# A five-block encoder on one core: another order of the steps in the stage between the two expert layers

## The chip, the core and the metric

The kernel runs on one core of a Trainium2 chip. The metric is the device time of one execution in microseconds (us), from launch to end, as the median of several runs. Inside the profiled execution, times are counted from the first instruction of its span.

## The reference, cut to what matters

The input is 16 images of 256 x 256 in float32, treated as 16 sequences of 256 tokens with 256 features. Five blocks follow one another, each with a residual and a layer norm: a wavelet block with attention, a mixture of 8 experts with two chosen per token, a "quantum" block (cumulative products of cosines, two layer norms of its own and a small feed-forward part), and a second mixture of 8 experts with one chosen per token. The change lies in the stage that computes the third block and the routing of the fourth:

```python
h = _layernorm(h + ffn(h))                      # end of the first expert layer
attn_out = cumprod(cos(h per head of 16))       # 16 heads of 16
x1 = layer_norm(h + attn_out, gamma1, beta1)
q = cumprod(cos(x1[..., :16]))
y = relu(q @ w1.T + b1) @ w2.T + b2             # 16 -> 1024 -> 256
h = _layernorm(h + layer_norm(x1 + y, gamma2, beta2))
logits = h @ wg;  top1 = argmax(logits)
rank = cumsum(one_hot(top1))[top1] - 1          # place in the chosen expert's buffer
```

## The kernel before, in words

The program has four stages: `attention`, `experts`, `middle` and `last_experts`. Semaphores `quiet0` to `quiet2` stand between them, so a stage starts when all engines have left the one before it. The change is in `middle` alone.

`middle` goes over 16 images of 256 tokens, each image held as two tiles of 128 tokens (a 128 x 512 float32 operand). Its work on one image is cut into steps, and each step has an instruction group on one or more engines. By engine:

- SyncE: `load` (the two expert outputs of the image, `ya` and `yb`, lines 1405 and 1406) and `prep` (weights of the last stage).
- VectorE (DVE): `A1` adds `ya` and `yb` (line 1712) and takes mean and variance. `SC` is the cumulative product (1732), the residual add (1734) and the variance of the result. `XQ` is eight small instructions that make the angles of q from x1 (1743 to 1750). `RTa` and `RTb` reduce the angles of h (1718, 1725). `SQa`, `SQb` make q's products (1757, 1762). `R2` takes the variance of the feed-forward result from PSUM. `B2` makes the block's output and its variance (1776, 1785). `D` finds the best expert from the logits (1796 to 1806), `R` the rank and the row to write to (1811 to 1817). Variances are always lines 1695, 1698 and 1705.
- GpSimd (POOL): `root0` to `root3` take the inverse square root of a variance (1438, 1440 or 1442, 1443). `h2b` and `x1g` are one 128 x 512 add and one multiply, with SBUF operands on both sides (1457, 1450). `scatter` writes an image's rows to their experts with two indirect DMAs (1463, 1466).
- ScalarE (ACT): `h2`, `x1`, `h3` apply a normalisation (1579), `tn`, `sin`, `qsin` belong to the angles and cosines, `qc`, `qT`, `T` copy out or split operands, `F1` is the ReLU (1654).
- TensorE (PE): `qT` (transposes, 1502), `F1` (8 matmuls, 1511), `F2` (2 x 10 matmuls, 1520 to 1527, the second layer with the residual and the bias added in PSUM), `T` (transposes 1537 and the logits 1545), `rk` (five matmuls that count ranks, 1551 to 1555).

The chain of one image is: load, A1, root0, h2, tn, RTa, RTb, sin, SC, root1, x1, XQ, qsin, SQa, qc, SQb, qT, F1, F2, R2, root2, B2, root3, h3, T, D, rk, R, scatter. h2b and x1g hang beside it: h2b is wanted by B2, x1g by F2.

Each engine runs its steps strictly in the order in which they are written. That order is one list, `STEPS`, gone through once per turn by every engine (`turns`, line 1389), and each step has a letter that says which image it works on in this turn. Before, A1, root0 and h2 work one image ahead (`n1`), the angles, SC and root1 on the turn's own image (`n`), x1, XQ, q, F1, F2, h2b and x1g one behind (`m`), R2, root2 and B2 two (`f`), root3, h3 and T three (`p`), and D, rk, R and scatter four (`q`). A turn that has all its images is called full here. Buffers: `ya`, `yb` and `h2b` have three, `h2`, `h3` and `x1g` two, and `sum_`, `sum2`, `x1`, `xq` one.

Of the kernel before, what the change touches and what calls it, by code (L numbers as in the profile page):

```python
# [16 lines left out]
IMAGES, SEQ, D = 16, 256, 256  # L17
# [7 lines left out]
F0, F1, FA = 512, 1024, 1024  # L25
# [72 lines left out]
def tower(nc, a, out):  # L98
# [20 lines left out]
    with ctx:  # L119
# [60 lines left out]
        with nc.Block() as block:  # L180
            used = attention(nc, block, a, s, zones("_a"), ctx0, load_weights, lambda sp, e: load_bias(sp, 0, bias0, e, s["b_in0"]), h0_d, rows0_d, ident, before, ones, iota8, cnt,
                             lane, tile_no, ones8, sends0, minus_half)
            experts(nc, block, s, ctx, used, zone0, weights0, bias0, load_fixed, rows0_d, y0_d, cnt, ident, iota8, lane, tile_no, ones8)
            ctx0.close()
            middle(nc, block, a, s, ctx, zone_m, fixed_weights, load_weights, lambda sp, e: load_bias(sp, 1, bias1, e, s["w_in1"][e]), y0_d, rows1_d, ident, before, ones, iota8, cnt, away1, rank1, minus_half)
            last_experts(nc, block, s, ctx, zone1, weights1, bias1, load_weights, load_bias, rows1_d, gate1_d, out, cnt, rank1, away1,
                         ident, iota8, lane, tile_no, ones8, minus_half)
# [52 lines left out]
def attention(nc, block, a, s, zone, sems, load_weights, load_bias, h0_d, rows0_d, ident, before, ones, iota8, cnt, lane, tile_no, ones8, sends0,  # L240
# [17 lines left out]
    with ExitStack() as psum:  # L258
# [69 lines left out]
        def head(k, j):  # L328
            return 8 * (j // 2) + 2 * k + j % 2

        STEPS = [("weights", "o"), ("shift_1", "t"), ("tsum", "n2"), ("av_3", "p"),
# [11 lines left out]

        AHEAD = {"n2": 0, "f": -1, "n": -2, "t": -3, "p": -4, "o": -5}

        def turns(run):

            for turn in range(IMAGES + 5):
                for step, who in STEPS:
                    name, _, k = step.partition("_")  # L350
                    i = turn + AHEAD[who]
                    if name in run and 0 <= i < IMAGES:
# [972 lines left out]
def middle(nc, block, a, s, ctx, zone, fixed_weights, load_weights, load_bias, y0_d, rows1_d, ident, before, ones, iota8, cnt,  # L1325
# [17 lines left out]
    with ExitStack() as psum:  # L1343
# [5 lines left out]
        h2 = [sb(f"h2_{u}", [P, TPI, D]) for u in range(2)]  # L1349
        token = sb("token", [P, TILES, 4], I32)  # L1350
        sb = zone["free"]
        h3 = [sb(f"h3_{u}", [P, TPI, WIDE_ROW]) for u in range(2)]
# [8 lines left out]
        h2b = [sb(f"h2b_{u}", [P, TPI, D]) for u in range(RING)]  # L1361
# [3 lines left out]
        x1 = sb("x1_", [P, TPI, D])  # L1365
        x1g = [sb(f"x1g{u}", [P, TPI, D]) for u in range(2)]
        qstack = sb("qstack", [P, TPI, QS], F32R)
        qT = sb("qT", [QS, SEQ], F32R)
# [5 lines left out]
        both, rk, prod = (sb("both1", [P, TPI, E], BF16), sb("rk1", [P, TPI, E]), sb("prod1", [P, TPI, E]))  # L1374
# [3 lines left out]
        q = {n: sem("m_" + n) for n in names}  # L1378
# [1 line left out]
        y_in = [sem(f"m_y_in{u}") for u in range(RING)]  # L1380
        rows_out = [s["rows_out1"], s["rows_out1_odd"]]

        STEPS = [("x1", "m"), ("tn", "n"), ("root3", "p"), ("XQ", "m"), ("RTa", "n"), ("qsin", "m"), ("D", "q"), ("h2b", "m"), ("SQa", "m"),
# [3 lines left out]
        AHEAD = {"n2": 2, "n1": 1, "n": 0, "m": -1, "f": -2, "p": -3, "q": -4}  # L1387

        def turns(run):

            for turn in range(-2, IMAGES + 4):
                for step, who in STEPS:
                    i = turn + AHEAD[who]
                    if step in run and 0 <= i < IMAGES:
                        run[step](i)
# [4 lines left out]
        @block.sync  # L1400
        def _(sp):
            def load(i):
                if i >= RING:
                    sp.wait_ge(q["sum_ok"], i - RING + 1)
                sp.dma_start(ya[i % RING][:], y_v[0, i]).then_inc(y_in[i % RING], 16)
                sp.dma_start(yb[i % RING][:], y_v[1, i]).then_inc(y_in[i % RING], 16)

            def prefetch(i):
                if i in (2, 4, 6, 8):
                    load_weights(sp, 1, i // 2 - 1)  # L1410
                if i in (10, 12):
                    load_bias(sp, i // 2 - 5)

            def later(i):
                if i >= RING:
                    load(i)

            sp.wait_ge(s["quiet1"], 4)
            load(0)
            sp.wait_ge(y_in[0], 32)  # L1420
            load(1)
            load(2)
            turns({"load": later, "prep": prefetch})
            sp.sem_inc(s["quiet2"], 1)

        @block.gpsimd
        def _(pool):
# [32 lines left out]
            def scatter(i):  # L1460
# [4 lines left out]
                for t in range(TPI):  # L1465
                    pool.indirect_dma_start(out=rows1_d, out_offset=bass.IndirectOffsetOnAxis(ap=row_i[i % 2][:, t, :], axis=0),
                                            in_=h3[i % 2][:, t, :].bitcast(I32), in_offset=None).then_inc(rows_out[i % 2], 16)

            turns({"root0": lambda i: root(i, 0),
                   "root1": lambda i: root(i, 1), "root2": lambda i: root(i, 2), "root3": lambda i: root(i, 3),  # L1470
                   "x1g": x1g_, "h2b": h2b_, "scatter": scatter})
# [3 lines left out]
        def _(pe):  # L1475
# [73 lines left out]
            def rk_(i):  # L1549
# [5 lines left out]
                nc.tensor.matmul(bank[7][:, 2 * E:3 * E], ones[:], both[:, 1], start=False, stop=True).then_inc(q["rk_ps"], 1)  # L1555

            turns({"qT": qT_, "F1": F1, "F2": F2, "T": T, "rk": rk_})
            nc.tensor.drain().then_inc(s["quiet2"], 1)

# [552 lines left out]
```

## Time and profile before

| | us |
|---|---|
| runs | 1459.07, 1467.62, 1469.88 |
| median | 1467.62 |
| the profiled execution | 1459.07 |
| its span, first to last instruction | 1457.1 |
| mean granted TensorE clock, share of 2.4 GHz | 0.908 |
| `middle`, from its first A1 to the end of its last indirect DMA | 824.9 to 1123.7 |
| `last_experts`, from there to the end | 1123.7 to 1457.1 |

The profiled execution is the fastest of the three. 2.0 us of its time lie outside the span. A timeline row reads: start, duration, engine, line, operation, what is written from what is read, and in brackets the idle time of the engine ahead of it with what ended it. PEld is TensorE's weight load, which runs beside its matmuls. A window row reads: from and to, length, the busy time of PE, PEld, DVE, ACT and POOL with their instruction counts, the mean granted TensorE clock (1.00 is 2.4 GHz, 0.50 is 1.2 GHz), the DMA share and GB/s.

### The profile page before, as it was taken

Reading aid. Unit: us, or ns where it says so; the run is one execution under the profiler, and the core shown is the slowest. Engines: PE = TensorE matmul, PEld = TensorE weight load, DVE = VectorE, ACT = ScalarE, POOL = GpSimd, SP = SyncE. Lnnn points to the kernel's source line nnn. Section 1 sums busy time; section 2 is a strip of 40 time slices with the busy share of each in tenths; the row PEclk is TensorE's granted clock in tenths of the full one; section 3 lists DMA queues with packets and bytes.
Section 4 is the critical chain, followed back from the end, with each engine's and each line's share of the span. In section 5 each row is a group of like instructions: output and inputs, shape, how many; then the busy total and the mean of one; then the engine's idle time right before and its main releaser. Section 6 shows DMA issues by size and latency. Waiting matters only on the chain. (4 is left out here: it accounts for less than half of the span.)

```text
span 1457.1 us, 23635 instructions
## 1 busy us (share of the span) xinstructions
PE 1249.6 (86%) x6856; PEld 891.0 (61%) x6856; DVE 951.5 (65%) x2759; ACT 529.5 (36%) x999; POOL 716.4 (49%) x912
## 2 busy tenths in 40 slices
PE   1379888889998679999999478999984999999997
PEld 0256556566675446666666357777773576767665
DVE  6667978977887355555555579999975344444443
ACT  1125455455665312222222366666651211111111
POOL 6664285282321245544444256666664354454543
PEclk9879899898999779999999778778886899999999
DMA  6557485476775514111121323321000920110000
GB/s 176 79 74 139 76 113 136 72 112 143 147 152 115 175 62 111 65 62 61 65 65 46 126 95 122 107 66 48 15 16 33 330 67 29 33 33 28 27 18 12
DMA packets 88714, 125.79 MB, mean 86 GB/s; under 512 B 17728, under 2 KB 71630, under 8 KB 87632
## 3 DMA queue, kind: packets, MB, share of 16 engines
q1 hardware_dynamic: 68800, 84.61, 26.0%
q0 software_dynamic: 16416, 38.46, 8.6%
q10 hardware_dynamic: 3376, 1.22, 0.4%
q8 instruction: 61, 1.00, 0.3%
q14 instruction: 61, 0.50, 0.1%
HBM read 70.71 MB, written 31.01 MB: 70 GB/s over the span
## 5 line engine op out<-in xcount | busy, mean ns | idle before, releaser
L1009 DVE TENSOR_REDUCE top_a_a<-s_bank 128x4 f32<-128x1024 f32 x128 | 155.7, 1216 | 36.0 <-PE s_bank L659 34.7
L1970 PE MATMUL ebank<-w,exT 128*128 x312 | 143.3, 603 | 0.7 <-ACT exT L2016 0.7
L570 POOL DMA_INDIRECT rows_d<-h_a,row_i_a x64 | 63.6, 993 | 161.5 <-DVE row_i_a L1094 146.6
L1981 PE MATMUL ebank<-w,ehT 128*128 x624 | 141.2, 379 | 0.9 <-ACT ehT L2024 0.9
L1527 PE MATMUL mbank<-w2T_m,fhT_m 128*128 128x256 f32 x512 | 140.8, 437 | 0.0
L838 ACT ACTIVATE prob_a<-s_bank 128x1024 f32<-128x1024 f32 x128 | 130.9, 1023 | 19.9 <-PE s_bank L680 18.2
L1207 PE MATMUL ebank<-w,exT 128*128 x284 | 135.5, 600 | 0.6 <-ACT exT L1254 0.6
L1219 PE MATMUL ebank<-w,ehT 128*128 x568 | 134.5, 380 | 0.8 <-ACT ehT L1260 0.8
L1164 POOL DMA_INDIRECT ex<-rows_d,tile_row x71 | 72.3, 1019 | 124.2 <-DVE ey L1292 109.1
L1527 PEld LDWEIGHTS mbank<-w2T_m,fhT_m 128*128 128x128 f32 x512 | 117.5, 230 | 22.4
L1981 PEld LDWEIGHTS ebank<-w,ehT 128*128 128x128 f32 x624 | 115.6, 190 | 15.7 <-issue 1.6
L1299 DVE TENSOR_TENSOR eh<-ebank,b 128x512 f32<-128x512 f32 x71 | 49.1, 691 | 96.6 <-PE ebank L1207 96.6
L1219 PEld LDWEIGHTS ebank<-w,ehT 128*128 128x128 f32 x568 | 102.5, 190 | 12.5 <-issue 1.5
L2054 DVE TENSOR_TENSOR eh<-ebank,b 128x512 f32<-128x512 f32 x78 | 54.0, 692 | 78.1 <-PE ebank L1970 78.1
L1970 PEld LDWEIGHTS ebank<-w,exT 128*128 128x128 f32 x312 | 57.3, 194 | 58.7 <-issue 58.7
L2024 ACT ACTIVATE ehT<-ebank 128x512 f32<-128x512 f32 x78 | 42.3, 595 | 138.7 <-PE ebank L1991 138.7
L1260 ACT ACTIVATE ehT<-ebank 128x512 f32<-128x512 f32 x71 | 42.4, 597 | 131.5 <-PE ebank L1229 131.5
L1169 POOL DMA_INDIRECT y_d<-ey,sent_to x71 | 72.6, 1022 | 34.8 <-issue 20.4
L659 PE MATMUL s_bank<-ks_a,qs_a 48*128 48x256 f32 x512 | 65.1, 335 | 22.1 <-DVE top_a_a L1009 21.9
L2063 DVE TENSOR_TENSOR ey<-ebank,b 128x256 f32<-128x256 f32 x39 | 16.5, 424 | 94.6 <-PE ebank L1981 94.6
L1438 POOL TENSOR_SCALAR rstd_m_m<-moments_m_m 128x2 f32<-128x2 f32 x64 | 26.0, 406 | 102.8 <-DVE minus_m_m L1705 74.5
L1919 POOL TENSOR_SCALAR erstd<-emoments 128x1 f32<-128x1 f32 x39 | 9.0, 231 | 136.7 <-DVE emoments L2077 136.7
(350 smaller groups left out, 2727.6 us busy)
## 6 DMA issues: line engine op xcount, KB each, us to landing
w<-in_L_ffn_W SPq DMA_DIRECT2D x16, 1024.0 KB, 10.4
qs_a<-parts_q_a SPq DMA_DIRECT2D x96, 128.0 KB
ks_a<-parts_k_a SPq DMA_DIRECT2D x96, 128.0 KB
w<-in_L_ffn_w SPq DMA_DIRECT2D x16, 512.0 KB, 6.3
image_a<-in_x SPq DMA_DIRECT2D x4, 1024.0 KB, 8.4
ya_m<-y_d SPq DMA_DIRECT2D x16, 256.0 KB, 2.8
yb_m<-y_d SPq DMA_DIRECT2D x16, 256.0 KB, 3.2
b<-in_L_ffn_b SPq DMA_DIRECT2D x8, 512.0 KB, 8.9
```

The costliest lines, as they stand in the source:

```text
L570: pool.indirect_dma_start(out=rows0_d, out_offset=bass.IndirectOffsetOnAxis(ap=row_i[i % 2][:, t, k:k + 1], axis=0), in_=h1[i % 2][:, t, : ...
L659: last = nc.tensor.matmul(s1_bank[:, g, t * SEQ:(t + 1) * SEQ], qs[i % RING][rows, j, t * P:(t + 1) * P], ks[i % RING][rows, j, :], start= ...
L838: nc.scalar.activation(prob[:, j % 4].rearrange("p g t s -> p (g t s)"), s2_bank[:].rearrange("p g s -> p (g s)"), ACT.Exp, scale=HD ** -0 ...
L1009: nc.vector.tensor_reduce(top[:, j].rearrange("p g t -> p (g t)"), s1_bank[:].rearrange("p g (t s) -> p (g t) s", t=TPI), axis=AX, op=ALU. ...
L1164: pool.indirect_dma_start(out=x[j % XR][:].bitcast(I32), out_offset=None, in_=rows_d, bounds_check=E * SLOTS - 1, oob_is_err=False, in_off ...
L1169: pool.indirect_dma_start(out=y_d, out_offset=bass.IndirectOffsetOnAxis(ap=sent_to[j % YR][:], axis=0), in_=y[j % YR][:], in_offset=None, ...
L1207: last = nc.tensor.matmul(bank[1 + j % 2][:], xT[j % 2][:, ch, :], w[:, bass.ds(e, 1), width * ch:width * (ch + 1)].rearrange("p a f -> p ...
L1219: last = nc.tensor.matmul(bank[4 + j % 2][:, 0:D], hT[j % 2][:, f, :], w[:, bass.ds(e, 1), at:at + D].rearrange("p a d -> p (a d)"), start ...
L1527: last = nc.tensor.matmul(b[:, t * D:(t + 1) * D], hT[:, f, t * P:(t + 1) * P], w2T[:, f, :], start=False, stop=f == FC - 1)
L1970: last = nc.tensor.matmul(bank[1 + n % 2][:], xT[j % 2][:, ch, :], w[:, bass.ds(e, 1), at:at + 512].rearrange("p a f -> p (a f)"), start=c ...
L1981: last = nc.tensor.matmul(bank[4 + j % 2][:, 0:D], hT[j % 2][:, f, :], w[:, bass.ds(e, 1), at:at + D].rearrange("p a d -> p (a d)"), start ...
L2054: nc.vector.tensor_tensor(h[n % HR][:], bank[1 + n % 2][:], b[:, bass.ds(e, 1), at:at + 512].rearrange("p a f -> p (a f)"), ALU.add).then_ ...
```

## The change

The list of steps is written anew, the letter `n1` and `q` are dropped, and the loop has one turn less at its end.

```diff
-        STEPS = [("x1", "m"), ("tn", "n"), ("root3", "p"), ("XQ", "m"), ("RTa", "n"), ("qsin", "m"), ("D", "q"), ("h2b", "m"), ("SQa", "m"),
...
+        STEPS = [("load", "n2"), ("A1", "n"), ("root0", "n"), ("SC", "m"), ("h2", "n"), ("root1", "m"), ("x1", "m"), ("h2b", "n"), ("tn", "n"),
...
-        AHEAD = {"n2": 2, "n1": 1, "n": 0, "m": -1, "f": -2, "p": -3, "q": -4}
+        AHEAD = {"n2": 2, "n": 0, "m": -1, "f": -2, "p": -3}
...
-            for turn in range(-2, IMAGES + 4):
+            for turn in range(-2, IMAGES + 3):
```

A1, root0 and h2 now work on the turn's own image, SC and root1 on the image one behind, h2b on the turn's own, root3 and h3 two behind, and T, D, rk, R and scatter three behind. No instruction is added or removed on any engine: each has as many rows as before.

On VectorE, in a full turn, this stands from SC onward before. The names: `prods_m` to `minus_m_m` after `sum_m` are SC, `z_m` to the next `minus_m_m` are B2, `xq_m` is the start of XQ, `lg_m` to `both_m` are D.

```order
 L1732 SCALAR_TENSOR_TENSOR prods_m<-cosv_m,cos_first_m 128x512
 L1734 TENSOR_TENSOR sum_m<-prods_m,h_0_m 128x512
 L1695 BN_STATS stats_m_m<-sum_m 128x6 x2
 L1698 BN_AGGR moments_m_m<-stats_m_m 128x2 x2
 L1705 TENSOR_SCALAR minus_m_m<-moments_m_m 128x2
 L1776 SCALAR_TENSOR_TENSOR z_m<-mbank,moments_m_m,a_gamma_m 128x256 x2
 L1785 SCALAR_TENSOR_TENSOR r_m<-z_m,rstd_m_m,h2b_m 128x256 x2
 L1695 BN_STATS stats_m_m<-r_m 128x6 x2
 L1698 BN_AGGR moments_m_m<-stats_m_m 128x2 x2
 L1705 TENSOR_SCALAR minus_m_m<-moments_m_m 128x2
 L1743 TENSOR_TENSOR xq_m<-x__m,a_gamma_m 128x32
 L1744 TENSOR_TENSOR xq_m<-xq_m,a_beta_m 128x32
```

The same place on VectorE after the change:

```order
 L1732 SCALAR_TENSOR_TENSOR prods_m<-cosv_m,cos_first_m 128x512
 L1734 TENSOR_TENSOR sum_m<-prods_m,h_0_m 128x512
 L1695 BN_STATS stats_m_m<-sum_m 128x6 x2
 L1698 BN_AGGR moments_m_m<-stats_m_m 128x2 x2
 L1705 TENSOR_SCALAR minus_m_m<-moments_m_m 128x2
 L1743 TENSOR_TENSOR xq_m<-x__m,a_gamma_m 128x32
 L1744 TENSOR_TENSOR xq_m<-xq_m,a_beta_m 128x32
```

B2 no longer stands between SC and XQ. It has gone to the turn's end, behind D and ahead of R, and A1 opens the next turn.

On GpSimd, one full turn before, from root0 (first row) over root2, root1, scatter and root3 to h2b and x1g:

```order
 L1438 TENSOR_SCALAR rstd_m_m<-moments_m_m 128x2
 L1440 TENSOR_TENSOR rstd_m_m<-rstd_m_m,minus_half 128x2
 L1438 TENSOR_SCALAR rstd_m_m<-moments_m_m 128x2
 L1442 TENSOR_TENSOR rstd_m_m<-rstd_m_m,minus_half 128x2
 L1443 TENSOR_TENSOR off_m_m<-minus_m_m,rstd_m_m 128x2
 L1463 COPY h_0_m<-token_m 128x2x4
 L1466 DMA rows_d<-h_0_m,row_i_m 33792x260 x2
 L1438 TENSOR_SCALAR rstd_m_m<-moments_m_m 128x2
 L1442 TENSOR_TENSOR rstd_m_m<-rstd_m_m,minus_half 128x2
 L1443 TENSOR_TENSOR off_m_m<-minus_m_m,rstd_m_m 128x2
 L1457 TENSOR_TENSOR h2b_m<-h_0_m,a_beta_m 128x512
 L1450 TENSOR_TENSOR x1g_m<-x__m,a_gamma_m 128x512
```

After the change, from scatter over root0 and root1 to h2b and x1g:

```order
 L1463 COPY h_0_m<-token_m 128x2x4
 L1466 DMA rows_d<-h_0_m,row_i_m 33792x260 x2
 L1438 TENSOR_SCALAR rstd_m_m<-moments_m_m 128x2
 L1442 TENSOR_TENSOR rstd_m_m<-rstd_m_m,minus_half 128x2
 L1443 TENSOR_TENSOR off_m_m<-minus_m_m,rstd_m_m 128x2
 L1438 TENSOR_SCALAR rstd_m_m<-moments_m_m 128x2
 L1442 TENSOR_TENSOR rstd_m_m<-rstd_m_m,minus_half 128x2
 L1443 TENSOR_TENSOR off_m_m<-minus_m_m,rstd_m_m 128x2
 L1457 TENSOR_TENSOR h2b_m<-h_0_m,a_beta_m 128x512
 L1450 TENSOR_TENSOR x1g_m<-x__m,a_gamma_m 128x512
```

Before, h2b and x1g follow root3, and in VectorE's order D stands at that time. Now they follow root1, which is fed by SC. The scatter stands at a turn's end, ahead of the next turn's root0.

## Rows read from the trace of the kernel before

**Rows 1.** Windows: busy time of each engine over the turns with an A1
```profile
857.50:1054.88 197.38, 179.60 (x773) 143.27 (x772) 181.59 (x618) 120.78 (x263) 128.97 (x186) 0.82 0.21 69
```
**Rows 2.** Timeline, VectorE, the first instruction of A1 in two turns
```profile
938.45 0.68 DVE L1712 TENSOR_TENSOR sum__m<-ya_m,yb_m 128x512 f32<-128x512 f32 x1
...
955.02 0.68 DVE L1712 TENSOR_TENSOR sum__m<-ya_m,yb_m 128x512 f32<-128x512 f32 x1
```
**Rows 3.** Timeline, VectorE, first instructions of R2, SC, B2, XQ, D and SQa
```profile
941.25 0.76 DVE L1695 BATCH_NORM_STATS2 stats_m_m<-mbank 128x6 f32<-128x256 f32 x2
...
942.21 1.19 DVE L1732 TENSOR_TENSOR_SCAN prods_m<-cosv_m,cos_first_m 128x512 f32<-128x512 f32 x1
...
945.42 0.88 DVE L1776 SCALAR_TENSOR_TENSOR z_m<-mbank,moments_m_m,a_gamma_m 128x256 f32<-128x256 f32 x2
...
948.56 0.19 DVE L1743 TENSOR_TENSOR xq_m<-x__m,a_gamma_m 128x32 f32<-128x32 f32 x1
...
950.83 0.17 DVE L1796 COPY lg_m<-mbank 128x16 f32<-128x16 f32 x1
...
954.21 0.21 DVE L1757 TENSOR_TENSOR_SCAN q_run_m<-q_cos_m,q_first_m 128x32 f32<-128x32 f32 x1
```
**Rows 4.** Timeline, GpSimd's h2b beside the last two instructions of D
```profile
951.76 1.27 POOL L1457 TENSOR_TENSOR h2b_m<-h_m,a_beta_m 128x512 f32<-128x512 f32 x1
951.78 1.28 DVE L1805 CAST idx_f_m<-where_m 128x2 f32<-128x2 uint32 x1
...
953.09 1.19 DVE L1806 TENSOR_TENSOR both_m<-iota,idx_f_m 128x16 bf16<-128x16 f32 x1
```
**Rows 5.** Timeline, the end of D beside a root, near the stage's end
```profile
1095.49 0.72 POOL L1442 TENSOR_TENSOR rstd_m_m<-rstd_m_m,minus_half 128x2 f32<-128x2 f32 x1
...
1095.95 0.17 DVE L1805 CAST idx_f_m<-where_m 128x2 f32<-128x2 uint32 x1
1096.16 0.17 DVE L1806 TENSOR_TENSOR both_m<-iota,idx_f_m 128x16 bf16<-128x16 f32 x1
```
**Rows 6.** Timeline, the third turn with an A1: SC's end, x1, XQ, x1g
```profile
850.38 0.17 DVE L1705 TENSOR_SCALAR minus_m_m<-moments_m_m 128x2 f32<-128x2 f32 x1
...
852.02 1.09 ACT L1579 ACTIVATE x__m<-sum_m,off_m_m,rstd_m_m 128x256 f32<-128x256 f32 x2 [0.25 <-POOL off_m_m L1443]
...
853.14 0.19 DVE L1743 TENSOR_TENSOR xq_m<-x__m,a_gamma_m 128x32 f32<-128x32 f32 x1 [2.59 <-ACT x__m L1579]
853.19 1.28 POOL L1450 TENSOR_TENSOR x1g_m<-x__m,a_gamma_m 128x512 f32<-128x512 f32 x1
853.37 1.14 DVE L1744 TENSOR_TENSOR xq_m<-xq_m,a_beta_m 128x32 f32<-128x32 f32 x1
```
**Rows 7.** TensorE in a full turn: F1's start, a window within F2, rk behind F2
```profile
941.77 0.71 PE L1511 MATMUL mbank<-qT_m,wq_m 80*128 80x256 f32 x4
...
943.20:949.40 6.20, 6.20 (x16) 4.85 (x17) 5.63 (x20) 4.54 (x9) 4.57 (x8) 0.51 0.22 56
...
951.03 0.38 PE L1520 MATMUL mbank<-shift_hl_m,ones_rm_m 33*128 33x256 f32 x1
...
955.33 0.17 PE L1551 MATMUL mbank<-both_m,before 128*128 128x8 bf16 x1
```
**Rows 8.** Timeline, fill and tail of the stage
```profile
845.46 0.68 DVE L1712 TENSOR_TENSOR sum__m<-ya_m,yb_m 128x512 f32<-128x512 f32 x1
...
860.73 0.76 DVE L1695 BATCH_NORM_STATS2 stats_m_m<-mbank 128x6 f32<-128x256 f32 x2 [1.27 <-PE mbank L1527]
...
1091.86 0.88 DVE L1776 SCALAR_TENSOR_TENSOR z_m<-mbank,moments_m_m,a_gamma_m 128x256 f32<-128x256 f32 x2 [1.14 <-POOL rstd_m_m L1440]
...
1105.02 0.17 PE L1551 MATMUL mbank<-both_m,before 128*128 128x8 bf16 x1
...
1106.47 1.06 PE L1545 MATMUL mbank<-wg_m,h3T_m 128*128 128x8 f32 x8 [0.69 <-ACT h3T_m L1660]
...
1120.56 0.16 DVE L1817 SCALAR_TENSOR_TENSOR row_i_m<-idx_f_m,rank 128x2 int32<-128x2 f32 x1
```

6 rows, old and new, of the table STEPS are left out of this document.

## The prediction, made before the changed kernel ran

> **What bounds the kernel now.** I read the windows first, to see which engine is busy where the change acts. Over the turns that start with an A1, 857.5 to 1054.88, VectorE is busy 181.6 of 197.4 us, TensorE 179.6, GpSimd 129.0 and ScalarE 120.8 [rows 1]. Two engines are near full, so the question is which of them the other waits for. The list of waits answers it: from 920 to 1054 VectorE has no wait at all on another engine, while TensorE waits for h3T and for the ReLU. VectorE sets the turn. The first instruction of A1 stands at 938.45 and at 955.02, so a full turn is 16.57 us [rows 2].
>
> The timeline shows what fills it. R2 takes 1.0 us (941.25 to 942.21), SC 3.2, B2 3.1, D 3.4 [rows 3]. D is odd: its last two instructions work on 2 and 16 elements a partition and take 1.28 and 1.19 us, and the first ends just as h2b on GpSimd ends [rows 4]. Where no such GpSimd instruction runs they take 0.17 us each [rows 5]. So 1.11 + 1.02 = 2.1 us of every full turn are VectorE held up behind h2b and x1g. Counted as busy, they are a wait. Without them VectorE has 14.4 us of work in a turn, and every other step follows the one before without a gap, because B2 stands between SC and XQ.
>
> **The change part by part.** No instruction comes or goes, so all terms are waits.
>
> First, the hold-up in D goes: h2b and x1g now follow root1, long before D. What stands beside D is root2, and beside a root D's last two took 0.17 us each [rows 5]. That is 2.1 us less a turn, to 14.4.
>
> Second, B2 leaves the place between SC and XQ. XQ needs x1, which needs root1, which needs SC's variance, and VectorE now has nothing to do meanwhile. The trace has this very case, in the early turns that have no B2 yet: SC's last instruction starts at 850.38 and XQ at 853.14, with 2.59 us of idle time that ends with x1 on ScalarE [rows 6]. That is 2.6 us more, to 17.0.
>
> Third, the hold-up comes back in XQ. h2b and x1g run right behind root1. h2b falls into VectorE's idle time and costs nothing. x1g starts at the same moment as XQ, since both wait for x1: at 853.19 against 853.14. XQ's first instruction gets through in 0.19 us, the second takes 1.14 us and ends when x1g does [rows 6]. That is 0.95 us more, to 17.95.
>
> Fourth, small ones. The scatter stands ahead of root0 on GpSimd; by my estimate root3, its copy and its two DMA issues last until 3.7 us into the turn. root0 then ends late enough that h2, which ScalarE runs ahead of x1, pushes x1 by about 0.2 us. D needs the logits: F2 of the previous turn ends some 10.0 us into the turn, T with its copy and logits takes 2.5 us as in the tail (rk starts at 1105.02, the logits end at 1107.53) [rows 8], but its copy on ScalarE queues behind qsin, so D starts about 0.15 us late. Together 0.35 us, to 18.3 us. Both have zero as their lower end. As upper ends I take 0.7 for the first (root0 and root1 one behind the other behind the scatter) and 1.0 for the second. B2 waits for root2, 1.14 us after R2 where nothing lies between [rows 8]; now SQb and D lie between, some 1.4 us, so it costs nothing. Without D that would be 1.1 us. R waits for rk, which waits for D, and B2 covers it. The DMAs of load have two turns of lead, the scatter's landing is wanted a turn later than before.
>
> TensorE in the new turn: F1 starts when rk is through, 14.7 us into the turn; F1 and F2 take 13.6 us (941.77 to 955.33) [rows 7], so F2 ends at 28.3, which is 10.0 in the next turn. R2 wants it at 12. So TensorE has about 2 us of slack towards R2 and almost none towards the logits.
>
> **Fill and tail.** Up to 845.46, the third A1, the order of steps on VectorE is nearly the same as before, so that time stands [rows 8]. The turn from there now holds R2, SQb and B2 of image 0 too. F2 of image 0 ends at 860.7, as before, and VectorE waits for it [rows 8]. R2 1.0, the uncovered root2 1.1 and B2 3.1 follow: the next A1 is at 866.0. Then come thirteen full turns (3 to 15): 13 x 18.3 = 237.9, to 1103.9. In turn 16 F1 of the last image starts after about 14.0 us (F2 of image 14 to 10.0, T 2.4, D 1.3, rk 0.3), and F1 with F2 takes 13.6: TensorE is through at 1131.5. Before, the last F2 ended at 1105.0 and the last row index was made at 1120.7, 15.7 us later [rows 8]. That tail stays, plus 0.3 us because D of image 14 now stands ahead of B2 of image 15: 1147.6. Against 1120.7 the stage ends 26.9 us later. The two turns fewer are in this already: they shorten nothing, as the turns at the ends are chains of waits.
>
> The last stage starts when the middle one is done and has its own bound, matmuls back to back. It moves as a block. So the profiled execution of 1459.07 us (span 1457.1) would take 1486.0. It is 8.55 us below the median of 1467.62; set on the median, 1494.5.
>
> **Where the Trainium skill says otherwise.** The clean pair in D ran beside a root: GpSimd's 0.72 us instruction lasts until 1096.21, and the cast that starts at 1095.95 took 0.17 us [rows 5]. A hold-up for the whole GpSimd instruction, as with h2b, did not happen there. The Trainium skill, "SBUF — State Buffer", section "Who interferes with whom", says that the shared port pair is an exclusive lock which is held for the whole instruction, whoever comes first. By that rule root3 would hold up the next turn's A1 add and root2 the end of D, an estimate of 0.4 us a turn, and the sum would be 1499.7. I go by the row, where the small root costs nothing.
>
> **The rivals.**
>
> *TensorE becomes the bound.* Within F2 the granted clock is 0.51, that is 1.2 GHz, from 943.2 to 949.4, after a stretch with little matmul work, and F2's second half at 2.4 GHz takes 4.3 us (951.03 to 955.33) against 6.9 for the first [rows 7]. Before, F2's end and the next F1 lie 3.0 us apart (955.33 to 941.77 + 16.57); in the new order 4.7. If all of F2 then ran at 1.2 GHz it would take 2.6 us more. The loop F1 13.6 + 2.6, T and logits 2.5, D 1.3, rk 0.3 is 20.3 us, 2.0 us above my turn, and the time 1494.5 + 26 = 1520.5. Against it: the clock is low for 6 of 16.6 us already, and the low stretch can as well fall on the time when TensorE waits. The Trainium skill, "TensorE: Matmul & The Clock Gate", section "Why this matters for your kernels", warns of idle gaps between bursts of matmuls, which bring the clock back to half. Chance 0.10.
>
> *The hold-up doesn't fall on XQ.* If x1g comes a little later than XQ's instructions, or they slip through, the third term goes: 13 x 0.95 = 12.4 us less, 1482.1. For it: start times lie 0.05 us apart. Against it: two early turns of before show the hold-up, the same each time. Chance 0.10.
>
> *The shorter pipeline wins.* Not slower than before needs a turn of 18.3 - 26.9/13 = 16.2 us. That takes one thing: that XQ finds x1 ready. Then terms two and three go (x1g would be done too or wait behind), the turn is 14.45 + 0.35 = 14.8 by VectorE and is set by TensorE's loop. That loop is at least 13.6 + 2.5 - 0.7 (the idle part ahead of the logits) = 15.4 us, so the time would be 1494.5 - 13 x 2.9 = 1456.8. It decides at x1's start: root1 takes about 1.5 us behind SC, x1 1.09 us, and the idle 2.59 us of [rows 6] would have to shrink below 0.5. Nothing between SC and XQ in the new order gives it that. Chance 0.04.
>
> *The change doesn't order what it says.* Turn length as before because both orders meet the same bound (TensorE's loop): 1467.6. Against it stands that VectorE, not TensorE, is without waits. Chance 0.04.
>
> **How the numbers follow.** The forecast has 0.72: a turn of 17.95 to 18.9, so 1490 to 1502, and the runs of before lie up to 8.6 us apart. The range takes in the second rival (1482) and most of the first: 1479 to 1516. A measurement of this kernel tells about 1%, 14.7 us, from no change. Slower by over 1% are the forecast, the TensorE rival and about half of the second rival's lower edge: 0.91. Within 1%: 0.05. Faster: 0.04.
>
> **What would show it.** In the profile after: A1 to A1 18.3 us in the full turns; XQ's first instruction with 2.5 to 2.8 us idle, ended by x1; the second at 1.14 us; D's last two at 0.17 us; the last row index near 1147.6 and the last stage unchanged at 333 us. If VectorE waits at lg (line 1796) or R2 for TensorE by over 1 us a turn, the first rival holds. If XQ does not wait, the prediction is wrong at its main term.

## The result, and the profile after

The changed kernel takes 1489.39 us in the median of 5 runs (1488.09 to 1491.39), the kernel before 1467.62 beside it. The ratio is 1.0163, with an interval of 1.0138 to 1.0187: slower by 1.6%. The forecast was 1494.5, with a range of 1479 to 1516. The profile shows a further execution, of 1496.9 us.

The first view is again the timeline of VectorE, here over one full turn (start, duration, engine, line, operation; in brackets the idle time ahead and what ended it):

```profile
952.72 0.69 DVE L1712 TENSOR_TENSOR sum__m<-ya_m,yb_m 128x512 f32<-128x512 f32 x1
...
957.65 0.17 DVE L1705 TENSOR_SCALAR minus_m_m<-moments_m_m 128x2 f32<-128x2 f32 x1
960.41 0.19 DVE L1743 TENSOR_TENSOR xq_m<-x__m,a_gamma_m 128x32 f32<-128x32 f32 x1 [2.59 <-ACT x__m L1579]
960.64 1.15 DVE L1744 TENSOR_TENSOR xq_m<-xq_m,a_beta_m 128x32 f32<-128x32 f32 x1
...
965.55 0.17 DVE L1796 COPY lg_m<-mbank 128x16 f32<-128x16 f32 x1
...
966.32 0.15 DVE L1803 TENSOR_TENSOR away<-lg_m,best_m 128x16 f32<-128x16 f32 x1
966.51 0.17 DVE L1805 CAST idx_f_m<-where_m 128x2 f32<-128x2 uint32 x1
966.71 0.18 DVE L1806 TENSOR_TENSOR both_m<-iota,idx_f_m 128x16 bf16<-128x16 f32 x1
966.90 0.88 DVE L1776 SCALAR_TENSOR_TENSOR z_m<-mbank,moments_m_m,a_gamma_m 128x256 f32<-128x256 f32 x2
...
970.98 0.69 DVE L1712 TENSOR_TENSOR sum__m<-ya_m,yb_m 128x512 f32<-128x512 f32 x1
```

The turn is 970.98 - 952.72 = 18.26 us, against 16.57 [rows 2]. SC's last instruction is over at 957.82, and XQ starts at 960.41 after 2.59 us of idle time that x1 ends: the same number as in the early turns of before [rows 6]. XQ's second instruction takes 1.15 us. D's last two, which took 1.28 and 1.19 us [rows 4], take 0.17 and 0.18.

The list of waits from 870 to 1110 (total us, times, longest) says that this is so in every turn. VectorE's only other waits there are two in the fill, 3.1 us at R2 of the first image and 1.1 us at its B2. In the full turns of before, from 920 to 1054, VectorE had none at all:

```profile
DVE xq_m L1743 <- ACT x__m L1579: 33.7, 13, 2.6
...
PE mbank L1551 <- DVE both_m L1806: 10.2, 12, 1.1
```

The windows over the twelve turns from 879.43 give their mean, 219.59 / 12 = 18.30 us, and the busy time (PE, PEld, DVE, ACT, POOL, then the granted clock):

```profile
879.43:1099.02 219.59, 188.41 (x782) 148.09 (x782) 173.76 (x638) 121.03 (x264) 114.51 (x191) 0.78 0.22 73
```

VectorE is busy 173.76 / 12 = 14.5 us a turn, of which 1.0 is XQ's hold-up. Before, it was 181.59 of 197.38 us [rows 1]. TensorE now has 31.2 / 12 = 2.6 us a turn without work, against 17.8 / 12 = 1.5 [rows 1].

GpSimd's timeline shows what runs beside XQ and beside D, and why XQ starts when it does:

```profile
955.31 1.28 POOL L1466 DMA_INDIRECT rows_d<-h_m,row_i_m  x1 [0.30 <-issue]
956.62 0.24 POOL L1438 TENSOR_SCALAR rstd_m_m<-moments_m_m 128x2 f32<-128x2 f32 x1
...
959.00 0.20 POOL L1443 TENSOR_TENSOR off_m_m<-minus_m_m,rstd_m_m 128x2 f32<-128x2 f32 x1
959.22 1.27 POOL L1457 TENSOR_TENSOR h2b_m<-h_m,a_beta_m 128x512 f32<-128x512 f32 x1
960.46 1.29 POOL L1450 TENSOR_TENSOR x1g_m<-x__m,a_gamma_m 128x512 f32<-128x512 f32 x1
...
965.90 0.71 POOL L1440 TENSOR_TENSOR rstd_m_m<-rstd_m_m,minus_half 128x2 f32<-128x2 f32 x1
```

The scatter's second issue lasts until 956.59, and root0 and root1 follow it without a gap; root1's last row ends at 959.20 and x1 runs from 959.29 on ScalarE. XQ stands 7.69 us behind A1, as in the early turn of before, where no scatter stood ahead (845.46 to 853.14, 7.68) [rows 6, 8]. Root1 starts 0.26 us behind the start of SC's last instruction in both (957.91 and 957.65; 850.64 and 850.38). So GpSimd's queue is through with root0 just in time: it has become a second path to x1, as long as VectorE's.

On TensorE, these are the windows with granted clock over one turn's F1, F2's first half and its second, and F1's first row in this turn and in the next:

```profile
967.10:971.30 4.20, 3.94 (x16) 3.02 (x15) 3.70 (x15) 2.18 (x4) 0.93 (x2) 0.50 0.03 6
971.30:977.32 6.02, 6.02 (x17) 4.62 (x15) 4.54 (x13) 2.09 (x4) 5.06 (x10) 0.58 0.43 134
977.32:981.62 4.30, 4.30 (x20) 3.66 (x20) 2.70 (x9) 2.72 (x6) 2.66 (x3) 1.00 0.00 0
```
```profile
967.10 1.20 PE L1511 MATMUL mbank<-qT_m,wq_m 80*128 80x256 f32 x4
...
985.54 0.71 PE L1511 MATMUL mbank<-qT_m,wq_m 80*128 80x256 f32 x4
```

In this turn they take 14.5 us (967.10 to 981.62) against 13.6 in the turn of [rows 7]. The second half is unchanged at 4.30 us and at 2.4 GHz. F1 already runs at 1.2 GHz. TensorE had stood idle for 0.86 us just ahead, waiting for D's both_m; the granted clock is 0.51 over this stretch (966.05 to 966.95) and 1.00 over the microsecond before it, with qT in it. But this is the longest such turn. In the next one F1 starts at 2.4 GHz again, as in [rows 7]. From F1's first matmul to the end of F2's last, images 3 to 14 take 13.2 to 14.7 us here, 13.8 in the mean, and 12.5 to 14.4 us before, 13.5 in the mean. The mean granted clock gives, by an estimate (twice what it lacks to 1.00, times the turn), about 8 us of each turn at 1.2 GHz (0.78 of 18.30 us), against about 6 (0.82 of 197.38 / 12 = 16.45 us) [rows 1].

Fill and tail on VectorE's timeline:

```profile
859.17 0.68 DVE L1712 TENSOR_TENSOR sum__m<-ya_m,yb_m 128x512 f32<-128x512 f32 x1
...
874.10 0.76 DVE L1695 BATCH_NORM_STATS2 stats_m_m<-mbank 128x6 f32<-128x256 f32 x2 [3.10 <-PE mbank L1527]
...
1159.49 0.16 DVE L1817 SCALAR_TENSOR_TENSOR row_i_m<-idx_f_m,rank 128x2 int32<-128x2 f32 x1
```

From the stage's first A1 to its last row index it is 1159.49 - 838.29 = 321.2 us, against 1120.56 - 824.91 = 295.65 before: 25.6 us more. Below, this span is called the stage's length. The rest behind it is the same within 1 us (335.7 and 336.5). The stages ahead of it, which the change leaves alone, took 13.4 us longer in this one profiled execution (838.29 against 824.91). In the profiled executions of the kernels below, which share them, they took from 825.8 to 833.6 us, so they vary by themselves, and the whole span of a single profile says little. Stage lengths and turns are therefore compared below beside the medians.

### The profile page after: what moved, and what is told of

It reads as the page before. It is cut to its first block, busy times and chain, and to the rows that moved or that the text cites. A ratio compares the mean times of both kernels' runs of the same rounds, so it can differ in the third digit from the quotient of the medians.

```text
span 1495.2 us, 23635 instructions
## 1 busy us (share of the span) xinstructions
PE 1268.4 (85%) x6856; PEld 902.0 (60%) x6856; DVE 941.1 (63%) x2759; ACT 529.3 (35%) x999; POOL 696.5 (47%) x912
## 3 DMA queue, kind: packets, MB, share of 16 engines
q1 hardware_dynamic: 68800, 84.61, 25.6%
## 4 chain that ended last, share of the span: by engine, by line
PE 57%; DVE 20%; POOL 11%; issue 6%; ACT 2%; DMA 2%; SPq 1%; DVEq 0%; another core or an unknown queue 0%; POOLq 0%; ACTq 0%
PE ebank L1970 9%; PE ebank L1981 9%; PE ebank L1207 8%; PE ebank L1219 8%; PE bank L636 3%; DVE top_a_a L1009 3%; DVE product_a L894 2%; PE ebank L1991 2%; PE av_bank L692 2%; PE ebank L1229 2%; POOL rows_d L1466 2%; POOL rstd_m_m L1442 2%; PE s_bank L659 2%; PE mbank L1527 2%; PE s_bank L680 2%
## 5 line engine op out<-in xcount | busy, mean ns | idle before, releaser
L659 PE MATMUL s_bank<-ks_a,qs_a 48*128 48x256 f32 x512 | 65.4, 336 | 23.4 <-DVE top_a_a L1009 19.2
L1438 POOL TENSOR_SCALAR rstd_m_m<-moments_m_m 128x2 f32<-128x2 f32 x64 | 16.4, 256 | 145.6 <-DVE minus_m_m L1705 77.5
L692 PE MATMUL av_bank<-prob_a,vx_a 128*32 128x256 f32 x1024 | 75.0, 414 | 0.4 <-ACT heads_a L845 0.2
```

Source lines behind the costliest of these rows:

```text
L659: last = nc.tensor.matmul(s1_bank[:, g, t * SEQ:(t + 1) * SEQ], qs[i % RING][rows, j, t * P:(t + 1) * P], ks[i % RING][rows, j, :], start= ...
L692: last = nc.tensor.matmul(av_bank[32 * j:32 * j + 32, 0:SEQ], vx[i % RING][:, t, head(k, j), :], prob[:, (2 * k + j % 2) % 4, j // 2, t, : ...
```

## The experiments

The theory: the turn is the sum along VectorE's row. It lost D's hold-up and gained the idle time ahead of XQ and XQ's own hold-up. The rival: the turn is set by a loop over several engines (F2, T, logits, D, rk, the next F1), and the wait at XQ is only where slack shows. Each experiment puts one of these right and looks for what it gives back. Where an edit adds lines, the line numbers behind it are one to three higher.

**XQ's hold-up alone.** x1g is made to wait until VectorE has finished RTb, so that it runs beside R2:

```
 def x1g(i):
+    pool.wait_ge(q["arg_ok"], min(i + 2, IMAGES))
```

> The changed order with one wait added on GpSimd: x1g starts only when RTb is done, so it runs beside R2, whose operands come from PSUM. The hold-up of XQ goes (second instruction 0.19 us) and, other than behind root2, D should not be held up. VectorE alone would then have a turn of 17.3 us. The loop that the first runs showed (F1, F2, T with copy and logits, D, rk, F1 again), 18.05 us with B2 between SC and XQ, lies above that. Expected: turn 17.8 to 18.1, ratio 1.011 to 1.015. Rival (VectorE alone decides): turn 17.3, ratio 1.008.

Measured: 1483.07 us, ratio 1.0127 (1.011 to 1.0144), the stage 313.9 us long (7.3 less than after), the turn 17.59 in most turns. The timeline, VectorE and GpSimd:

```profile
969.85 0.19 DVE L1744 TENSOR_TENSOR xq_m<-x__m,a_gamma_m 128x32 f32<-128x32 f32 x1 [2.59 <-ACT x__m L1580]
970.08 0.19 DVE L1745 TENSOR_TENSOR xq_m<-xq_m,a_beta_m 128x32 f32<-128x32 f32 x1
...
973.91 0.50 DVE L1763 TENSOR_TENSOR qstack_m<-q_run_m,qstack_m 128x32 fp32r<-128x32 f32 x1
```
```profile
973.09 1.26 POOL L1451 TENSOR_TENSOR x1g_m<-x__m,a_gamma_m 128x512 f32<-128x512 f32 x1 [3.17 <-DVE arg_m L1726]
```

XQ's second row falls from 1.15 to 0.19 us and SQb's rises from 0.16 to 0.50 us, as it meets x1g's end. The turn should lose 0.96 - 0.34 = 0.62 us; it lost 0.67. The two rows of R2 beside x1g kept their time (0.74 and 0.25). So the third term is real and is a stall of VectorE. The 2.59 us ahead of XQ are untouched.

**The same with rk behind F1** on every engine's list, to see if D and rk, which stand ahead of F1, hold the turn:

```
-... ("qT", "m"), ("rk", "p"), ("B2", "f"), ("root3", "f"), ("R", "p"), ("F1", "m"), ("h3", "f"), ...
+... ("qT", "m"), ("B2", "f"), ("root3", "f"), ("R", "p"), ("F1", "m"), ("rk", "p"), ("h3", "f"), ...
```

> As the kernel before it, and rk stands behind F1 on TensorE, so F1 no longer waits for D. That opens the TensorE loop: F1 and F2 13.3 to 14.5 us, T 2.5, qT and its copy 0.8, so 16.6 to 17.8; VectorE 17.3. Expected turn 17.3 to 17.6, ratio 1.004 to 1.009, clearly under the run without the move. If D's place ahead of F1 plays no part, both runs are the same.

Measured: 1482.85 us, ratio 1.0126 (1.0111 to 1.014), turn 17.59, stage 313.2. A gain was expected and nothing moved: in this kernel TensorE's wait for both_m is slack.

**The other cure for XQ's hold-up.** x1g goes behind root2, with no wait added:

```
-... ("R2", "f"), ("x1g", "m"), ("qc", "m"), ("SQb", "m"), ("sin", "n"), ("prep", "n"), ("root2", "f"), ("D", "p"), ...
+... ("R2", "f"), ("qc", "m"), ("SQb", "m"), ("sin", "n"), ("prep", "n"), ("root2", "f"), ("x1g", "m"), ("D", "p"), ...
```

> The changed order with one edit: x1g stands behind root2 on GpSimd, so it no longer runs beside XQ. If the hold-up of XQ is GpSimd's x1g, XQ's second instruction falls from 1.15 to 0.19 us, B2's r (two SBUF inputs) is held up by about 0.3 us instead, and VectorE alone would have a turn of 17.6 us: 8 us less than the changed kernel (1481, ratio 1.010). If the loop through TensorE, D and rk lies just under 18.26 us, less comes out: a turn of about 17.8 and a gain of 4 to 6 us. If the hold-up is something else, the second instruction stays at 1.15 us and the time at 1489.

Measured: 1496.65 us, ratio 1.0206 (1.0183 to 1.023), the stage 325.8 us long: slower than after, a miss. On VectorE's timeline XQ is clean, and D is hit. Then TensorE's rk:

```profile
975.95 0.19 DVE L1744 TENSOR_TENSOR xq_m<-xq_m,a_beta_m 128x32 f32<-128x32 f32 x1
...
981.06 1.16 DVE L1806 TENSOR_TENSOR both_m<-iota,idx_f_m 128x16 bf16<-128x16 f32 x1
```
```profile
982.27 0.19 PE L1551 MATMUL mbank<-both_m,before 128*128 128x8 bf16 x1 [1.85 <-DVE both_m L1806]
```

x1g (980.93 to 982.19) runs beside D's last instruction. The same 1 us now delays both_m, and with it rk and F1, while TensorE stands idle for 1.85 us instead of 0.86. Turns are 18.2 and 18.7 by turns, where the same hold-up in XQ left them at 18.26, and from 900 to 1050 VectorE waits three times for the logits, up to 0.7 us. So where a stall falls decides its price. That it is paid by way of rk and F1 is read from these waits; rk behind F1 was not tried on this kernel. In other turns x1g meets L1803, `away` (0.71 us), the instruction that takes 0.15 us beside root2 in after.

**Fill the idle time.** B2, root3 and h3 go one turn later, so that B2 of the image before stands between SC and XQ again:

```
-... ("x1", "m"), ("h2b", "n"), ("tn", "n"), ("XQ", "m"), ("qsin", "m"), ("T", "p"), ...
+... ("x1", "m"), ("B2", "p"), ("h2b", "n"), ("tn", "n"), ("XQ", "m"), ("qsin", "m"), ("root3", "p"), ("h3", "p"), ("T", "p"), ...
```

> The changed order with one edit: B2 (with root3 and h3) is done one turn later and stands between SC and XQ again, as before. Theory A (VectorE alone sets the turn; the idle 2.59 us ahead of XQ is a pure loss): B2's 3.1 us fill it, XQ has no idle time, the turn falls from 18.26 to about 15.7 us plus some hold-up by GpSimd, the time by about 25 us, to or below the kernel before (ratio 0.99 to 1.00). Theory B (a second loop lies just under it: F1 and F2 13.3 to 14.5 us, T and logits 2.5, D 1.3, rk 0.3, because D, rk and F1 now follow T in the same turn): XQ's idle time goes as well, but the turn stays at 17.5 to 18 us with VectorE waiting for the logits at D instead; the time falls by 4 to 9 us only, ratio 1.009 to 1.013.

Measured: 1489.47 us, ratio 1.0158 (1.0133 to 1.0182), above both expectations and the same as after, and a stage of 321.3 us. The idle time ahead of XQ is gone, and the list of waits (900 to 1050) shows what took its place:

```profile
DVE qstack_m L1762 <- ACT qstack_m L1641: 6.7, 9, 1.0
DVE lg_m L1796 <- PE mbank L1545: 5.9, 8, 1.0
DVE rk_m L1811 <- PE mbank L1555: 3.1, 8, 0.4
...
PE mbank L1551 <- DVE both_m L1806: 9.0, 8, 1.2
```

VectorE now waits for qc, for the logits and for rk, TensorE for D and for h3. As it waits for the logits in nearly every turn behind its wait for qc, the logits come last. B2, root3, h3, T, logits, D, rk and F1 stand in one turn one behind the other, a loop of 18.05 us. So the rival is right about this order: with B2 between SC and XQ, root3, h3 and T have to follow in the same turn, and the loop binds at nearly the same length. This is read from the waits; no edit opened this loop. In the kernel before, T works on an image whose B2 ran a turn earlier, and with that lead B2 can stand there for nothing.

**The kernel before with B2 alone moved** behind D, root3 behind it:

```
-... ("tn", "n"), ("root3", "p"), ("XQ", "m"), ("RTa", "n"), ("qsin", "m"), ("D", "q"), ("h2b", "m"), ... ("F2", "m"), ("B2", "f"), ("h2", "n1")]
+... ("tn", "n"), ("XQ", "m"), ("RTa", "n"), ("qsin", "m"), ("D", "q"), ("B2", "p"), ("root3", "p"), ("h2b", "m"), ... ("F2", "m"), ("h2", "n1")]
```

> The order before with one part of the change alone: B2 (with root3) leaves the place between SC and XQ and stands behind D. Theory: XQ gets 2.6 us of idle time as in the changed kernel; h2b and x1g follow root3, so they leave D (its last two instructions fall to 0.17 us each) and hold up SQa, RTb or A1 instead, 1 to 2 us. Turn 18.1 to 19.0, time 1467.6 + 13 x (1.5 to 2.4) = 1487 to 1499, ratio 1.013 to 1.021: this one part makes the whole loss. Rival (VectorE has slack in the order before, TensorE's loop of about 16.5 us sets it): a part of the 2.6 us is absorbed, ratio under 1.008.

Measured: 1525.34 us, ratio 1.0411 (1.0386 to 1.0436), turns of 20.7 to 21.05, well beyond what was expected. The waits from 900 to 1050 name a second cost of the same size:

```profile
DVE qstack_m L1762 <- ACT qstack_m L1641: 21.0, 8, 2.6
DVE xq_m L1743 <- ACT x__m L1579: 18.1, 7, 2.6
```

The first is not x1's. In ScalarE's order qc, which SQb needs, stands behind h3, and h3 waits for root3, which now comes late. So h3 was put behind SQb as well:

```
-... ("h3", "p"), ("qc", "m"), ("RTb", "n"), ("sin", "n"), ("prep", "n"), ("SQb", "m"), ("rk", "q"), ...
+... ("qc", "m"), ("RTb", "n"), ("sin", "n"), ("prep", "n"), ("SQb", "m"), ("h3", "p"), ("rk", "q"), ...
```

> The order before with B2 and root3 behind D, and h3 behind sin on ScalarE, so that qc no longer queues behind h3. In the run with B2 behind D alone VectorE had two waits of 2.6 us a turn, one at XQ for x1 and one at SQb for qc. Theory: the second goes, the first stays; turn 14.45 + 2.6 + 1.1 to 2.1 of hold-up = 18.2 to 19.1 us, ratio 1.014 to 1.023, near the changed kernel. If the first wait is not B2's place but comes with the other, both go and the turn is under 17 us.

Measured: 1499.03 us, ratio 1.0225 (1.0196 to 1.0254), turns of 18.85 and 19.2. VectorE waits at XQ, and beside that up to 0.5 us in four turns within B2. Its timeline:

```profile
942.42 1.00 DVE L1705 TENSOR_SCALAR minus_m_m<-moments_m_m 128x2 f32<-128x2 f32 x1
...
943.61 1.04 DVE L1814 TENSOR_TENSOR prod_m<-both_m,rk_m 128x16 f32<-128x16 bf16 x1
...
951.88 0.19 DVE L1743 TENSOR_TENSOR xq_m<-x__m,a_gamma_m 128x32 f32<-128x32 f32 x1 [2.59 <-ACT x__m L1579]
...
955.30 0.17 DVE L1806 TENSOR_TENSOR both_m<-iota,idx_f_m 128x16 bf16<-128x16 f32 x1
```

h2b and x1g (942.13 to 944.62) now hold up one instruction of A1 and one of R, 0.83 and 0.87 us, where 0.17 is their time in before. The prediction's kind of sum fits: 16.57 - 2.1 + 2.59 + 1.7 = 18.8, against 18.85 and 19.2. It is the change's main cost with its saving and without its other parts.

**The kernel before without D's hold-up.** x1g waits for the next A1, and h2b goes behind root1, on the next image, and waits for B2 of the image two before:

```
 def x1g(i):
+    pool.wait_ge(q["sum_ok"], min(i + 3, IMAGES))
 def h2b(i):
-    if i >= RING:
-        pool.wait_ge(q["r3_ok"], i - RING + 1)
+    if i >= 2:
+        pool.wait_ge(q["r3_ok"], i - 1)
-... ("D", "q"), ("h2b", "m"), ("SQa", "m"), ... ("root1", "n"), ...
+... ("D", "q"), ("SQa", "m"), ... ("root1", "n"), ("h2b", "n"), ...
```

> The order before with the two GpSimd instructions out of D: x1g waits for the next A1's add and runs beside its variance, h2b runs beside B2's variance. Theory A (VectorE alone sets the turn before): the 2.1 us come back, turn 14.5 us, 13 x 2.1 = 27 us less, ratio 0.982. Theory B (TensorE's own loop, F1, F2, transposes, copy, logits, is 16.5 us too): D's last two fall to 0.17 us, but VectorE then waits elsewhere and the turn stays at 16.4 to 16.6 us, ratio 0.998 to 1.002.

Measured: 1464.15 us, ratio 0.9983 (0.9966 to 1.0001), turns of 16.6 to 16.7: no gain, although D's last two fell to 0.22 and 0.18 us. So the hold-up that the prediction booked as 2.1 us of saving is worth nothing in the order of before. Two limits could stand behind it. TensorE's loop is one: with T split and the logits put behind F1,

```
-... ("SC", "n"), ("T", "p"), ... ("F1", "m"), ("scatter", "q"), ...
+... ("SC", "n"), ("Ta", "p"), ("T", "p"), ... ("F1", "m"), ("Tb", "p"), ("scatter", "q"), ...
```

it should open. (Ta is T's transposes, Tb the logits' matmuls; T is ScalarE's copy between.) This edit alone in the kernel before, then both edits:

> The order before with T split on TensorE: the logits stand behind F1, the transposes stay. F1 then waits only for q, and the idle time for h3T goes: TensorE's loop falls from 16.5 to about 15.5 us. VectorE still has its 16.58 us with 2.1 us of hold-up. If both loops are equally long in the kernel before, the turn stays at 16.5 to 16.6 us and the ratio at 0.997 to 1.002. If TensorE alone set it, ratio 0.990.

> The order before with both: x1g and h2b out of D, and the logits behind F1. If two loops of equal length bound the kernel before, only this one is faster: the turn falls to the longer of VectorE's 14.5 and TensorE's 15.5 us, 13 x 1.0 = 13 us less, ratio 0.985 to 0.993. If VectorE alone or TensorE alone sets the turn, one of the two single edits must show the same gain as this.

Measured: 1461.26 us, ratio 0.9972 (0.9955 to 0.9989) alone, and 1459.54, ratio 0.9964 (0.9951 to 0.9977) with both. Turns stay at 16.6 in both: a miss, as TensorE's loop was not the limit of the second. ScalarE's and VectorE's timelines with both edits show the other one:

```profile
958.79 1.09 ACT L1582 ACTIVATE h_m<-r_m,off_m_m,rstd_m_m 128x256 f32<-128x256 f32 x2 [2.12 <-DMA rows_d<-h_m,row_i_m]
959.78 0.21 ACT L1643 ACTIVATE qstack_m<-q_run_m 128x32 fp32r<-128x32 f32 x1
```
```profile
960.15 0.19 DVE L1765 TENSOR_TENSOR qstack_m<-q_run_m,qstack_m 128x32 fp32r<-128x32 f32 x1 [1.64 <-ACT qstack_m L1644]
```

h3 writes into the buffer from which a scatter is still reading, waits 2.12 us for it to land, and qc stands behind h3. It is the same place in ScalarE's order as in the experiment with B2. Putting h3 behind qc takes it away:

```
-... ("h3", "p"), ("qc", "m"), ...
+... ("qc", "m"), ("h3", "p"), ...
```

> As the one before it, but T with its logits stays ahead of F1. If TensorE's loop (F1, F2, transposes, copy, logits) of about 16.5 us is a bound of its own, the turn stays at 16.4 to 16.6 us although VectorE has nothing to wait for but TensorE, ratio 0.997 to 1.001. If that loop has slack, this kernel is as fast as the one with the logits behind F1.

> The order before with x1g and h2b out of D, the logits behind F1, and h3 behind qc. Taking the hold-up away had left VectorE waiting up to 1.9 us a turn at SQb for qc, which stood on ScalarE behind h3, which waited for the landing of a scatter. With qc ahead of h3 that wait goes. Turn: the longer of VectorE's 14.5 and TensorE's 15.5 us, ratio 0.988 to 0.994. If the turn stays at 16.6, TensorE's loop does not depend on the logits as reckoned.

In the first text "the one before it" is the kernel with all three edits, which the second is about. Measured: without the logits edit 1457.23 us, ratio 0.9934 (0.991 to 0.9958), a stage of 288.2 us. This is faster than expected: turns of 14.9 to 16.6 us in the main, 15.94 in the mean over the last eleven, not 16.4 to 16.6. From 900 to 1050 VectorE waits for TensorE alone:

```profile
DVE rk_m L1812 <- PE mbank L1556: 9.3, 6, 1.7
```

With all three edits 1448.48, ratio 0.9887 (0.9867 to 0.9906), a stage of 279.3 us against 295.65: faster than both kernels. Its list of waits and its windows over 900 to 1050:

```profile
DVE rk_m L1814 <- PE mbank L1558: 8.2, 6, 1.9
```
```profile
900.00:1050.00 150.00, 140.43 (x633) 112.95 (x633) 130.78 (x503) 97.38 (x213) 107.39 (x154) 0.84 0.20 65
```

The full turns vary from 14.8 to 16.8, and the last eleven turns are 15.46 in the mean. The short ones are 0.4 us above the 14.4 that the prediction read out of the trace as VectorE's own work; in the long ones VectorE waits for TensorE, which is busy 140 of 150 us. What remained was whether this came from the two edits of order alone. So the last kernel has both of them and keeps the hold-up:

> The kernel before with the logits behind F1 and h3 behind qc, but with h2b and x1g left where they are, beside D. It is the kernel with all three edits less the removal of the hold-up. Theory: with both other limits open, VectorE's row alone sets the turn, and the row still holds the 2.1 us of hold-up in D: turns of 16.4 to 16.6, ratio 0.994 to 0.999, so that the hold-up's removal is what brought the rest down to 0.9887. Rival: the gain came from the two edits of order alone and the hold-up is worth nothing anywhere: turns near 15.5 us, ratio 0.987 to 0.991.

Measured: 1464.27 us, ratio 0.9991 (0.9975 to 1.0007), a stage of 293.6 us, turns of 16.55 in the mean over the last eleven and most of them of 16.57 to 16.60. VectorE has one wait, of 0.2 us, and D's last two stand as before:

```profile
922.96 1.27 DVE L1807 CAST idx_f_m<-where_m 128x2 f32<-128x2 uint32 x1
924.27 1.20 DVE L1808 TENSOR_TENSOR both_m<-iota,idx_f_m 128x16 bf16<-128x16 f32 x1
```

The two kernels differ by the hold-up alone: 0.9991 with it, 0.9887 without it, 16.55 and 15.46 us a turn. So the hold-up costs 1.1 us a turn where the other two limits are open. The kernel before has two limits at 16.6 us, VectorE's row with the hold-up in it and qc behind h3, and a third not far below, TensorE's loop over the logits, which leaves 15.94 when the other two are gone. Taking away the hold-up alone or the logits alone gives next to nothing (0.9983 and 0.9972). Of the three pairs, only hold-up and h3 together bring more (0.9934; the others 0.9964 and 0.9991). h3 behind qc alone was not run.

## Why the prediction came out right, and where its steps did not

*The idle time ahead of XQ (+2.6 us a turn)* came out at 2.59 in every full turn, and the experiment with B2 alone shows it in the other order too, as a wait that B2's move by itself makes. Filled again in the changed order it gave nothing back, since there a loop of 18.05 us takes its place.

*XQ's hold-up (+0.95)* measured 1.15 - 0.19 = 0.96. The rival that the pair of instructions slips through did not happen, though the start times lie 0.05 us apart. Taking it away gave 0.67 us back, since another instruction took 0.34.

*D's hold-up (-2.1)* is gone in the profile, and in the sum it holds: 16.57 - 2.1 + 2.6 + 0.95 = 18.0. In before, however, this stall was cover as much as cost. Removing it there gave nothing measurable. The prediction read "VectorE has no waits" as "VectorE's row alone sets the turn", and the experiments show another limit at 16.6 us, qc behind h3, and one at about 15.9, the loop over the logits. In the changed kernel the sum along the row holds with the term in full, as the row has grown past these lengths. Had the change removed only the hold-up, the same reading would have forecast some 12 x 2.1 = 25 us of gain where none came. That the forecast's total did not suffer from this step was luck.

*The small ones (+0.35)* are right in size and wrong in cause. The step said that the scatter pushes x1 by 0.2 us and that D starts 0.15 us late for the logits. x1 came no later than in the early turns. The logits end on TensorE at 965.51 and D copies them at 965.55, right behind the instruction before it, so that was just in time. What fills the term is VectorE's own overlap. The slot from RTa's start to that of the next instruction is 0.72 us in after (963.03 to 963.75) and was 0.61 before (950.22 to 950.83 [rows 3]), where D's copy and not RTb, which reads RTa's result, came next. After, then before:

```profile
963.03 0.68 DVE L1718 SCALAR_TENSOR_TENSOR rest_m<-turnsn_m,h_m 128x512 f32<-128x512 f32 x1
963.75 0.69 DVE L1725 SCALAR_TENSOR_TENSOR arg_m<-turnsn_m,rest_m 128x512 f32<-128x512 f32 x1
```
```profile
950.22 0.68 DVE L1718 SCALAR_TENSOR_TENSOR rest_m<-turnsn_m,h_m 128x512 f32<-128x512 f32 x1
```

D's hold-up, counted from start to start, gave back 2.04 us and not 2.13. The other 0.1 us is spread over steps by 0.03 us each, and over two of the twelve turns that took 18.4 us.

*TensorE as the bound* (1520.5) did not happen. F1 and F2 grew by 0.4 us in the mean, not by 2.6, and this growth stayed within its slack of about 2 us towards R2. The forecast's 13.6 us was one turn of before out of 12.5 to 14.4. The loop over D, rk and F1 was not the bound either: with x1g beside R2 and rk behind F1 nothing moved. TensorE did spend more of each turn at 1.2 GHz, about 8 us instead of 6, with 2.6 us idle instead of 1.5. The Trainium skill, "TensorE: Matmul & The Clock Gate", section "Why this matters for your kernels", warns of idle gaps between bursts of matmuls, after which the clock is back at half. The trace agrees in direction, with these numbers; what it cost, 0.4 us, lay outside the path.

*A hold-up beside the small roots.* In after, `away` (L1803, 128x16) starts and ends within root2's 0.71 us instruction (965.90 to 966.61) and takes 0.15 us; beside x1g it took 0.71. By the exclusive lock of the Trainium skill, "SBUF — State Buffer", section "Who interferes with whom", held for a whole instruction, it would have had to wait until 966.61. The 128x512 pairs agree with that rule, the 128x2 one does not, and the alternative of 1499.7 us missed.

*Fill, tail and the whole.* The two turns at the start came 0.3 us longer and 0.3 shorter than worked out, the twelve full ones were 18.30 against 18.3, and what follows the last A1 was 60.5 us against 62.0. The stage is 25.6 us longer, against 26.9. The medians differ by 21.8 us: 5 less than forecast. Of that 1.3 lie in the stage and 0.8 behind it, as single profiles have them; the other 3 are not settled. A single profiled execution was the base, and 1459.07 was the lowest of the runs of before.

## What to carry to other kernels

A step that stands between two dependent ones of an in-order engine has a price of its own: before moving it, find in the trace a turn without it, as the fill of a pipeline often has one, and read the idle time there. Price a stall at zero until the next limit behind it is known, since an engine without waits may be only just the last to arrive. And look at what stands in one queue behind an instruction that waits: here qc on ScalarE, which has no part in the matter, stood behind h3 and cost VectorE 2.6 us a turn in one kernel and hid the gain of another.

## What the runs showed of the hardware that was not expected

The hold-up works in both directions. In the kernel before with B2 and h3 moved, GpSimd's own small rows are stretched while VectorE runs SC's 128x512 scan and sum, as they are in the kernel before itself (1.03 us from 942.38, 1.20 from 943.49):

```profile
946.28 1.03 POOL L1438 TENSOR_SCALAR rstd_m_m<-moments_m_m 128x2 f32<-128x2 f32 x1 [0.38 <-DVE moments_m_m L1698]
947.39 1.20 POOL L1440 TENSOR_TENSOR rstd_m_m<-rstd_m_m,minus_half 128x2 f32<-128x2 f32 x1
```

They take 0.22 and 0.71 us in after. A DMA issue on GpSimd holds up too: in after, VectorE's 128x2 instruction beside the scatter's first issue takes 0.45 us instead of 0.17, and both end at 954.97 to 955.00. VectorE's next instruction starts at 954.60 all the same, so this cost its row nothing.

```profile
953.88 1.12 POOL L1466 DMA_INDIRECT rows_d<-h_m,row_i_m  x1 [0.29 <-POOL h_m L1463]
```
```profile
954.52 0.45 DVE L1705 TENSOR_SCALAR minus_m_m<-moments_m_m 128x2 f32<-128x2 f32 x1
```

And it depends on VectorE's instruction. In the kernel with x1g beside R2, R2's statistics, which read the matmul's bank, took 0.74 us beside x1g, the same as in after, where nothing of GpSimd ran beside them; the 128x32 one behind them lasted until x1g's end.
